# An FFN on TensorE: the up products issued in two portions, with half of the previous down product after each, instead of all up and then all down

## The diff under test

Task n+1's up products are issued as pairs 0 and 1, then the first half of task n's down product, then pairs 2 and 3, then the second half. The semaphore of a finished down product is raised after the second half. The first half now stands ahead of pairs 2 and 3 in TensorE's order. The programs of the other engines, the buffers and the banks stay as they were.

```diff
--- before.py
+++ after.py
@@ -412,13 +412,13 @@
             fin_mean(0, 4)
             fin_sq(0, 5)
 
-    def up(n):
+    def up(n, pairs=range(4)):
         slot, load = wslot(n)
         t.wait_ge(S[f'wl{slot}'], 16 * load)
         t.wait_ge(S['dve_yp'], n + 1)
         if n == 0:
             t.wait_ge(S['dve_s1'], 64)
-        for mp in range(4):
+        for mp in pairs:
             turn = 4 * n + mp
             if turn >= 2:
                 t.wait_ge(S['act_g'], turn - 1)
@@ -430,18 +430,18 @@
                                   start=(kc == 0), stop=(kc == 1))
             mm.then_inc(S['pe_up'], 1)
 
-    def down(n):
+    def down(n, dh):
         slot, _ = wslot(n)
         t.wait_ge(S['act_g'], 4 * n + 4)
         if n == 0:
             t.wait_ge(S['dve_f'], 3)
         else:
             t.wait_ge(S['dve_s2'], n)
-        for dh in range(2):
-            for mc in range(8):
-                mm = t.matmul(M.bank(4 + dh), M.Wdn[:, slot, mc, dh * 128:(dh + 1) * 128],
-                              M.hid[:, n % 2, mc, :], start=(mc == 0), stop=(mc == 7))
-        mm.then_inc(S['pe_dn'], 1)
+        for mc in range(8):
+            mm = t.matmul(M.bank(4 + dh), M.Wdn[:, slot, mc, dh * 128:(dh + 1) * 128],
+                          M.hid[:, n % 2, mc, :], start=(mc == 0), stop=(mc == 7))
+        if dh == 1:
+            mm.then_inc(S['pe_dn'], 1)
 
     def stats2(n):
         t.wait_ge(S['act_c'], n + 1)
@@ -455,12 +455,15 @@
     stats(31)
     for n in range(NT):
         if n + 1 < NT:
-            up(n + 1)
+            up(n + 1, (0, 1))
         if n == 1:
             fin_sq(1, 7)
         if n == 17:
             fin_mean(2, 7)
-        down(n)
+        down(n, 0)
+        if n + 1 < NT:
+            up(n + 1, (2, 3))
+        down(n, 1)
         if n == 0:
             fin_mean(1, 7)
         if n == 17:
```

## The program it belongs to

```python
x = layernorm(x + attn(x, ...))                # attn ends in o @ proj_w + proj_b
def ffn(x, up, down, perm):                    # up (16, 256, 1024), down (16, 1024, 256)
    t = x.reshape(8192, 4096)[:, perm].reshape(8192, 16, 256)
    t = einsum('bhd,hdm->bhm', t, up)
    t = gelu(t, approximate=False)
    t = einsum('bhm,hmd->bhd', t, down)
    return t.reshape(8192, 4096)[:, argsort(perm)]
x = layernorm(x + ffn(x, up, down, perm))
```

## Where the time went without the edit

| what | value |
| --- | --- |
| measured time, median of 3 (lowest to highest) | 1435.15 us (1433.41 to 1527.53) |
| the profiled execution's own time | 1430.88 us |
| span of its slowest core (all cores) | 1429.3 us (1413.0 to 1429.3) |
| granted TensorE clock, mean of each core | 0.962 to 0.967 |
| busy share: PE, PEld, VectorE, ScalarE, GpSimd | 88%, 39%, 60%, 42%, 12% |
| up matmuls, L428 (512) | 123.5 us busy, 27.8 us idle before them |
| down matmuls, L442 (512) | 115.7 us busy, 1.0 us idle before them |
| GELUs, L780 (128) | 124.4 us busy, 83.4 us idle before them |

### Its profile

The page is one execution under the profiler, slowest core; times in us unless marked ns, Lnnn a source line. Parts: engine busy times, 40 slices in busy tenths (PEclk is TensorE's granted clock), DMA queues, the critical chain, the costliest instruction groups (busy, mean ns, idle before and its releaser), DMA issues.

```text
span 1429.3 us, 19388 instructions; the slowest of 8 cores (1413.0 to 1429.3 us)
## 1 busy us (share of the span) xinstructions
PE 1253.0 (88%) x6352; PEld 559.0 (39%) x6352; DVE 859.8 (60%) x1061; ACT 606.8 (42%) x665; POOL 178.6 (12%) x202
## 2 busy tenths in 40 slices
PE   3999999999999999999998967899978899888800
PEld 1444444444444444444443545443323333333300
DVE  5986766666676676667532546233443554667794
ACT  2433333333333333333233646544546776766610
POOL 1000000000000000000001043144430000022265
PEclk9999999999999999999999988999999999999955
DMA  9977777677767777776877056344899950575233
GB/s 284 316 277 210 227 227 233 226 225 237 224 222 236 229 224 233 228 232 217 224 130 115 8 96 100 57 119 137 258 211 190 181 144 15 89 155 152 99 154 147
DMA packets 57233, 260.44 MB, mean 182 GB/s; under 512 B 7024, under 2 KB 7056, under 8 KB 52144
## 3 DMA queue, kind: packets, MB, share of 16 engines
q1 hardware_dynamic: 34560, 184.60, 40.0%
q0 software_dynamic: 22576, 74.60, 25.4%
HBM read 274.90 MB, written 25.17 MB: 210 GB/s over the span
## 4 chain that ended last, share of the span: by engine, by line
PE 69%; DMA 14%; DVE 6%; issue 6%; ACT 4%; POOL 1%; DVEq 0%; SPq 0%; ACTq 0%; POOLq 0%
PE PS L270 44%; PE PS L442 6%; PE PS L428 5%; PE PS L405 5%; PE PS L292 4%; DMA AR<-xeo 3%; DMA AR<-proj_w,c_perm 3%; ACT AR L780 2%; DVE AR L622 2%; DMA AR<-wq 2%; DMA AR<-xT,c_perm 2%; PE PS L383 2%; DMA AR<-y 2%; PE PS L308 1%; DMA AR<-wk 1%
## 5 line engine op out<-in xcount | busy, mean ns | idle before, releaser
L270 PE MATMUL PS<-AR 128*128 128x512 bf16 x3200 | 694.2, 380 | 32.1 <-DVE AR L489 27.9
L270 PEld LDWEIGHTS PS<-AR 128*128 128x128 bf16 x3200 | 312.7, 98 | 413.1 <-issue 39.5
L690 ACT ACTIVATE AR<-AR 128x1024 bf16<-128x1024 f32 x192 | 202.7, 1056 | 417.1 <-PE PS L270 404.4
L535 DVE TENSOR_TENSOR AR<-AR 128x512 bf16<-128x512 f32 x176 | 121.8, 692 | 145.6 <-PE PS L270 137.2
L780 ACT ACTIVATE AR<-PS 128x1024 bf16<-128x1024 f32 x128 | 124.4, 1021 | 83.4 <-PE PS L428 82.6
L428 PE MATMUL PS<-AR 128*128 128x512 bf16 x512 | 123.5, 380 | 27.8 <-ACT AR L780 20.2
L530 DVE TENSOR_TENSOR AR<-AR 128x512 f32<-128x512 f32 x176 | 121.8, 692 | 40.2 <-DVE AR L536 21.4
L405 PE MATMUL PS<-AR 128*128 128x512 bf16 x512 | 117.4, 383 | 7.3 <-DVE AR L637 6.2
L536 DVE TENSOR_TENSOR AR<-AR 128x512 bf16<-128x512 f32 x176 | 120.5, 685 | 0.0
L442 PE MATMUL PS<-AR 128*128 128x512 bf16 x512 | 115.7, 379 | 1.0 <-DVE AR L614 1.0
L637 DVE SCALAR_TENSOR_TENSOR AR<-PS,AR 128x512 f32<-128x512 f32 x64 | 47.3, 748 | 97.4 <-PE PS L405 77.9
(11 more groups left out here) (92 smaller groups left out, 997.6 us busy)
## 6 DMA issues: line engine op xcount, KB each, us to landing
AR<-conv_w SPq DMA_DIRECT2D x192, 768.0 KB, 5.4
AR<-ffn POOLq DMA_DIRECT2D x23, 1024.0 KB, 19.0
AR<-xeo SPq DMA_DIRECT2D x16, 1026.0 KB, 15.7
y<-AR SPq DMA_DIRECT2D x16, 512.0 KB
AR<-y SPq DMA_DIRECT2D x16, 512.0 KB, 10.4
AR<-wq POOLq DMA_DIRECT2D x1, 2048.0 KB, 25.3
AR<-wk POOLq DMA_DIRECT2D x1, 2048.0 KB, 16.9
AR<-wv POOLq DMA_DIRECT2D x1, 2048.0 KB, 16.5
```

Source lines behind the costliest of these rows:

```text
L270: mm = t.matmul(M.bank((c % 2) * 4 + j), u, M.V[:, g * 4 + k, j, :], start=first and not again, stop=(i == LAST[c] and k == 3 and not more))
L535: v.tensor_add(M.Uf[:, i % 2, 2, :], M.tsum, w[:, 2, :])
L690: s.activation(M.Uf[:, i % 2, 0:2, :], M.wstage[:, i % 3, 0:2, :], AF.Identity).then_inc(S['act_u'], 1)
```

## A guess before measuring

The prediction took TensorE to set the old pace and a chain through ScalarE's square the new; thirty rounds growing about 0.9 us gave 27 us, less 3 us, so 24 to 25 us and 1460 us, range 1446 to 1471 us.

## Measured

The edit cost 1.6% of the run time.

| | before | changed |
| --- | --- | --- |
| median of 6 runs | 1433.5 us | 1452.8 us |
| ratio, 95% interval | | 1.0156 (1.0114 to 1.0198) |
| span of the slowest core in the profiled execution | 1429.3 us | 1450.8 us |
| feed-forward part, first up to start of the last down matmuls, mean of 8 cores | 282.7 us | 302.3 us |

The kernel became slower by 1.6%: 19.3 us by the medians, 22 us by the ratio. In the mean of the eight cores the profiled span grew by 19.6 us (1421.9 to 1441.5 us), and the feed-forward part by 19.7 us, so all of it lies there. It is there on every core: 280.3 to 285.7 us before, 299.6 to 304.0 us after. A few slower, disturbed executions count in the medians but are left out of the ratios, and of the third experiment's times two are left, given singly.

The account below looks back on a forecast made before the run.

Parts of the forecast that it names:

- that hole of 0.46 us: TensorE's wait at up pair 2 for pair 0's GELU, 16.4 us in 29 waits; claimed to be removed.
- 5.01 us would pass from the start of pair 2 to the end of the square: ScalarE's two GELUs, copy and square behind pairs 2 and 3: 5.01 us, counted whole in the new round.
- stand for about 1.5 us: TensorE, done with its second down half at 7.1 us of the round, would then idle about 1.5 us.
- the round would be 9.11 us by the rows: Feed-forward round as a chain: 1.77, 1.77, 5.01 and 0.56 us, giving 9.11 us.
- a semaphore's delay: Estimated addition to the round's chain, taking it from 9.11 to 9.2 us.
- slack: In the old order the square ended 0.31 us before the column sums began.
- about 30 rounds would grow by 0.9 us: Feed-forward rounds in the new order: thirty, each about 0.9 us longer, 27 us in all.
- 3 us would come back: Taken off the loss because slower rounds give reloaded rows more time; VectorE's waits there held up products 7.0 us.
- nothing absorbed: Worse case for the whole kernel: no time comes back and GELU rounds with a table load slow too, 1466 us.
- the kernel would end near 1419 us: Strongest case for no loss: the square does not hold up the column sums, only the 16.4 us hole goes.

Follow-up runs that it names:

- the third experiment: The kernel before, with only ScalarE's copy and square moved ahead of GELUs 2 and 3; measured 1425.9 and 1430.8 us.

## Review

### Why the prediction was right

The main cause: putting half of the down product ahead of up pairs 2 and 3 moved the two GELUs of these pairs later, and the copy and the square that stand behind them in ScalarE's program with them. The column sums of the result and its square, which stand ahead of the next round's up products in TensorE's program, then waited 1.53 us for the square in most rounds, 48.2 us in 29 waits on the slowest core. A usual round, the time from one task to the next, grew from 8.24 to 9.17 us, and the kernel from 1433.5 to 1452.8 us (ratio 1.0156). With the copy and the square moved ahead of those two GELUs, and TensorE's program left as changed, the round was 7.57 us and the kernel took 1410.6 us; with the column sums moved behind the next two up pairs instead the round was also 7.57 us, and the kernel took 1415.6 us. Either way of taking away this one wait turns the loss into a gain, so the wait is shown to be the cause.

Point by point:

- That eight down matmuls would cover the GELU of pair 0, for which pair 2 of the up products waits, and close that hole of 0.46 us. Right: the up products' waits for GELUs fell from 20.2 to 2.7 us on the profiled cores, and a round without any wait took 7.57 us.
- That 5.01 us would pass from the start of pair 2 to the end of the square, whatever stands ahead of it. Right to the hundredth: in the changed kernel pair 2 starts at 1177.10 us and the square ends at 1182.11 us. Between them ScalarE ran the same four instructions (two GELUs, the copy, the square) in the same order, so a delay of their first input arrived undiminished at their last output.
- That TensorE would finish its second down half 7.1 us into the round and then stand for about 1.5 us. Measured: 7.08 us (1173.64 to 1180.72) and 1.53 us.
- That the round would be 9.11 us by the rows, 9.2 us with a semaphore's delay. Measured: 9.17 us; the column sums started 0.14 us after the square ended, where the forecast had set aside 0.09. The growth can be read off: pair 2 started 3.46 us into the round and not 2.36, so the square came 1.10 us later; 0.31 us of that was slack, and the 0.14 us came on top, which gives 0.93 us.
- That about 30 rounds would grow by 0.9 us, 27 us in all, and 3 us would come back, which leaves 24 to 25 us and gives 1460 us. Most rounds did grow by 0.93 us, which is 27.9 us for 30, but the feed-forward part grew by only 19.7 us. The term that was too small is what came back. The three rounds in which the kernel before waited for reloaded rows shrank by 2.5 us in place of growing by 2.8, which is 5.3 us; on each core the up products had waited there 3.3 to 7.0 us for VectorE, and after the change no such wait is listed on any core. The last two tasks gave 1.0 us. Rounds that had been longer than 8.24 us for other reasons gave about 4.2 us, such as the first of all, the one that closes the first half of the tokens (10.45 us before, 10.44 after) and those behind the two square roots (9.52 us before, 9.34 after on cores where the clock did not fall). That is 10.5 us in place of 3.
- A cost that the sum did not have: TensorE's granted clock fell to 0.50 behind two waits of 3.57 us, in the rounds behind the square roots, on four and five of the cores. It made these rounds up to 2.7 us longer than on the other cores, 2.3 us in the mean of the cores and 4.2 us on the slowest one. In the kernel before it had also fallen once, on five cores in rounds 22 to 24, so the net cost of the clock is smaller. The two misses run against each other, and the slowest core, which sets the time, grew by 21.5 us in the profiled executions where the mean grew by 19.6. That 1.7% and 1.6% lie so close is therefore in part luck; the mechanism and the size of the round are not.
- That nothing absorbed, with slower rounds around a table load, would give 1466 us. The rows of the forecast give 1435 + 27 = 1462 us and no price for the table load; the two rounds that end behind it grew by 0.75 and 1.11 us, much like the others.
- That without the wait for the square the kernel would end near 1419 us, by the 16.4 us of idle time at the hole. Too small a gain: 1410.6 us and 1415.6 us were measured. The round became 0.67 us shorter (8.24 to 7.57) where the trace had shown a hole of 0.46 us.

The order of the engines' programs explains the growth of the round. The Trainium skill states the rule for the queues in "TensorE: Matmul & The Clock Gate", Part 1: TensorE's queue can pull weight loads ahead of matmuls in flight, and ScalarE and VectorE are strictly first in, first out. The trace agrees: the sums' 1.53 us wait held up up products that needed nothing from them, and the copy and the square began only behind the two late GELUs.

The rival, that the halves of the down product cost the time themselves, is ruled out: both kernels that keep the halves and lose the wait run 1.1% and 1.3% faster than the kernel before.

### What to carry to other kernels

Before work is put ahead of a producer's input on one engine, follow that producer's engine in program order to its last output that the first engine needs in the same round, and compare the delay with the slack there: here the square came 1.10 us later in the round and met 0.31 us of slack. Where the slack is short, move that output ahead of the delayed work, or its consumer behind the next independent work; here either was worth 37 to 42 us against the split alone. A slower round gives waits on transfers back and a faster one brings them in again, so a gain or loss per round is not multiplied by all rounds: three rounds gave back 5.3 us here, and took 11.8 us when the round was 7.57 us.

### What the runs showed of the hardware

A wait of TensorE can cost more than the idle time that the trace shows: closing a hole of 0.46 us, in the kernel with the portions and the square ahead of the late GELUs, shortened the round from 8.24 to 7.57 us, by 0.67 us. The Trainium skill, in "Perfetto Trace Analysis", Tensor Engine Instruction (MATMUL, LD_WEIGHTS), says that the end of a matmul in the profile is an estimate and no observation. The starts here agree: eight matmuls are listed at 1.89 us, and the group behind them starts 1.73 us after they did, so listed groups overlap by 0.16 us where nothing waits. That overlap would account for 0.16 of the 0.21 us. The rest lies at pair 3: in the kernel before 1.77 us passed from the start of pair 2 to the first down matmul, 0.05 us more than where nothing waits (1.72 us), and the weight loads of pair 3 began 0.11 us after the GELU of pair 1 ended.

The granted clock showed a second thing. Behind the square roots of rounds 1 and 17 (each with a load of ScalarE's table, 1.28 us, ahead of it), the column sums of the changed kernel waited 3.57 us (3.58 on core 7). On core 1 the windows behind the first wait and around the second (us, busy us and instructions of PE, PEld, DVE, ACT, POOL, then the granted clock, the DMA share and GB/s) and the timeline read as follows; L383 is the column sums, L428 the up and L441 the down products.

```profile
1107.80:1111.20 3.40, 3.40 (x10) 1.18 (x10) 0.48 (x1) 1.45 (x2) 0.00 (x0) 0.50 0.97 149
...
1253.00:1258.90 5.90, 2.36 (x11) 0.88 (x9) 3.13 (x2) 5.76 (x6) 0.53 (x1) 0.92 0.78 128
1258.90:1263.30 4.40, 4.37 (x12) 1.40 (x13) 4.19 (x4) 1.33 (x2) 0.00 (x0) 0.50 0.91 188
```

```profile
1107.19 0.38 PE L383 MATMUL PS<-AR,c_ones 128*64 128x512 bf16 x1 [3.57 <-ACT AR L803]
...
1107.75 3.56 PE L428 MATMUL PS<-AR 128*128 128x512 bf16 x8
...
1258.93 0.61 PE L383 MATMUL PS<-AR,c_ones 128*64 128x512 bf16 x1 [3.57 <-ACT AR L803]
...
1259.93 3.59 PE L428 MATMUL PS<-AR 128*128 128x512 bf16 x8
1263.32 2.64 PE L441 MATMUL PS<-AR 128*128 128x512 bf16 x8
```

Behind both waits the granted clock was 0.50, the level of 1.2 GHz, and eight matmuls took 3.56 and 3.59 us in place of 1.90; the rounds were 10.86 and 12.02 us. On core 0 the same waits of 3.57 us were followed by matmuls of 1.90 us, and both rounds were 9.34 us. In this execution four cores had 10.81 to 10.86 us in the first of these rounds and five had 10.86 to 12.05 us in the second; the others had 9.34 or 9.35 us. The waits of 1.53 us in the rounds between left the clock at 1.00 (the stretch from 1150 to 1250 us of core 1). The lower clock thus cost up to 4.2 us on a core in the two rounds, 2.3 us in the mean; why it fell behind nine of these sixteen waits and not behind the other seven was not tried. The kernel before shows that a shorter wait can be followed by it too: on core 2 the clock was 0.50 behind a wait of 2.19 us for VectorE, and on core 3 it stayed at 1.00 behind one of 3.69 us.
